# The low half of the next expert's weights: from one GpSimd instruction in unit 0 to three VectorE instructions in unit 1

## The edit

GpSimd's subtraction in unit 0 is gone. VectorE does it instead in unit 1 of every expert but the last, one matrix (128x512) after each of the chunks 0, 1 and 2, behind what it does for the chunk; in chunk 2 that is after term. The third piece counts w_split. So that unit 1 can be told apart in the program, experts 1 to 6 now write out units 0 to 2, and the loop has two passes (units 3 to 6). ScalarE's w_hi stays in unit 0.

```diff
             with eng.Fori(0, E // 2 - 1) as pair:
                 for step in (1, 2):
                     start(pair * 2 + step, step % 2)
-                    units(pair * 2 + step, step % 2, 1)
+                    units(pair * 2 + step, step % 2, 3)
...
+            def low_weights(e, par, i):
+
+                if i == 0:
+                    ve.wait_ge(w_hi_done, e + 2)
+                ins = ve.tensor_tensor(w_lo[:, 1 - par, i], raw_w[:, 1 - par, i], w_hi[:, 1 - par, i].bitcast(F32),
+                                       ALU.subtract)
+                if i == 2:
+                    ins.then_inc(w_split, 1)
+
             def unit(e, par, t, d):
                 for j in range(FT):
                     times(e, t, j)
...
                     if is_first_expert(e):
                         next(last_steps, None)
+                    if isinstance(t, int) and t == 1 and j < 3 and not is_last(e):
+                        low_weights(e, par, j)
...
                 if isinstance(t, int) and t == 0:
                     if not is_first(e, t):
                         add(e - 1, NU - 1)
-                    if not is_last(e):
-
-                        gp.wait_ge(w_hi_done, e + 2)
-                        gp.tensor_tensor(w_lo[:, 1 - par], raw_w[:, 1 - par], w_hi[:, 1 - par].bitcast(F32),
-                                         ALU.subtract).then_inc(w_split, 1)
                 else:
                     add(e, t - 1)
```

## The computation

```python
x = hidden_states                                   # layernorm of the attention block's output
g = jnp.einsum('bsh,ehf->ebsf', x, w_gate)          # w_gate, w_up: 8 x 128 x 512
u = jnp.einsum('bsh,ehf->ebsf', x, w_up)
h = jax.nn.silu(g) * u
expert_out = jnp.einsum('ebsf,efh->ebsh', h, w_down)    # w_down: 8 x 512 x 128
out = jnp.einsum('ebsh,bse->bsh', expert_out, cw)       # cw: router weight of each token and expert
```

## Baseline

| what | value |
|---|---|
| time, median of 3 runs (range) | 1004.45 us (1003.81 to 1004.58) |
| span of the profiled execution | 1003.0 us |
| TensorE (PE) busy | 893.7 us, 89% of the span |
| VectorE (DVE) busy | 711.2 us, 71% |
| ScalarE (ACT) busy | 613.4 us, 61% |
| GpSimd (POOL) busy | 235.1 us, 23% |
| h_lo on VectorE, 256 times | 853 ns mean |
| w_lo on GpSimd in the experts, 7 times | 3477 ns median |
| TensorE idle before down's third matmul, until h_lo | 22.3 us in all |

### Its profile

How to read it: one execution, slowest core, us unless ns; L and a number is a source line. 1 busy time by engine, 2 the same in 40 slices (tenths; PEclk the granted TensorE clock), 3 DMA queues, 4 the chain that set the end, 5 groups by cost and what they waited for, 6 DMA issues and landing times. The chain is left out here.

```text
span 1003.0 us, 16663 instructions
## 1 busy us (share of the span) xinstructions
PE 893.7 (89%) x4803; PEld 563.1 (56%) x4803; DVE 711.2 (71%) x1624; ACT 613.4 (61%) x945; POOL 235.1 (23%) x294
## 2 busy tenths in 40 slices
PE   2499899999989988898899999999999999999990
PEld 1224333343333326676677777777777777777760
DVE  7765867869677564786677777677777677777882
ACT  2298988979889884354455555455454555555662
POOL 7233030220303003111211212112112112111665
PEclk9599999999999999899899999999999999999995
DMA  5000000000000004501410410401602402300001
GB/s 162 1 1 1 1 0 0 0 0 0 0 0 0 1 4 72 77 1 34 95 41 1 76 40 9 88 18 19 96 0 30 85 0 39 44 0 1 22 21 42
DMA packets 49103, 28.15 MB, mean 28 GB/s; under 512 B 1328, under 2 KB 47024, under 8 KB 49072
## 3 DMA queue, kind: packets, MB, share of 16 engines
q1 hardware_dynamic: 49072, 27.77, 14.5%
HBM read 25.54 MB, written 2.23 MB: 28 GB/s over the span
## 5 line engine op out<-in xcount | busy, mean ns | idle before, releaser
L1272 ACT ACTIVATE act_g<-gate 128x512 f32<-128x512 f32 x256 | 152.9, 597 | 281.4 <-PE up L1208 281.2
L1340 DVE TENSOR_TENSOR h<-act_g,up 128x512 f32<-128x512 f32 x256 | 175.7, 686 | 157.9 <-ACT act_g L1272 157.5
L522 ACT ACTIVATE probs<-scores 128x1024 f32<-128x1024 f32 x256 | 252.4, 1029 | 45.7 <-PE scores L375 44.0
L1347 DVE TENSOR_TENSOR h_lo<-h,h_hi 128x512 fp32r<-128x512 f32 x256 | 218.5, 853 | 0.0
L1434 POOL TENSOR_TENSOR acc<-acc,term 128x512 f32 (+1 forms) x56 | 72.5, 1294 | 417.8 <-DVE term L1361 417.8
L1279 ACT ACTIVATE h_hi<-h 128x512 fp32r<-128x512 f32 x256 | 160.0, 625 | 3.2 <-DVE h L1340 3.2
L389 PE MATMUL pv<-probs,V 128*32 128x512 f32 x1024 | 137.6, 610 | 0.0
L1222 PE MATMUL down<-h_lo,w_hi 128*128 128x512 f32 x256 | 108.9, 425 | 23.0 <-DVE h_lo L1347 22.3
L375 PE MATMUL scores<-QK 64*128 64x512 bf16 x512 | 100.2, 389 | 11.1 <-ACT probs L522 8.7
L375 PEld LDWEIGHTS scores<-QK 64*128 64x128 bf16 x512 | 25.0, 92 | 150.4 <-ACT probs L522 92.0
L1222 PE MATMUL down<-h_hi,w_hi 128*128 128x512 f32 x256 | 104.2, 407 | 3.8 <-ACT h_hi L1279 3.8
(11 more groups left out here) (126 smaller groups left out, 1139.0 us busy)
## 6 DMA issues: line engine op xcount, KB each, us to landing
cwb<-expert_weights SPq DMA_DIRECT2D x6, 2048.0 KB, 29.4
cwb<-expert_weights SPq DMA_DIRECT2D x2, 1792.0 KB, 35.5
x_all<-in_x SPq DMA_DIRECT2D x8, 256.0 KB, 4.1
raw_w<-in_w_gate SPq DMA_DIRECT2D x8, 256.0 KB, 28.1
raw_w<-in_w_up SPq DMA_DIRECT2D x8, 256.0 KB, 11.4
raw_w<-in_w_down SPq DMA_DIRECT2D x8, 256.0 KB, 10.1
out<-res SPq DMA_DIRECT2D x8, 256.0 KB, 2.3
cwb<-expert_weights SPq DMA_DIRECT2D x2, 256.0 KB, 7.4
```

What stands on the lines that cost most here:

```text
L522: act.activation(probs[:, n % 2, c * 2 * T:(c + 1) * 2 * T], S[half % 2][:], ACT.Exp, bias=1.0, scale=SCALE).then_inc(probs_ready, 1)
L1272: act.activation(act_g[:, j % 2], G[j % 2][:], ACT.Silu).then_inc(silu_done, 1)
L1340: ve.tensor_tensor(h[:, j], act_g[:, j % 2], U[j % 2][:], ALU.mult).then_inc(h_done, 1)
L1347: ve.tensor_tensor(h_lo[:, j], h[:, j], h_hi[:, j].bitcast(F32), ALU.subtract).then_inc(lo_done, 1)
```

## Timing with the edit

The kernel now needs 1.6% less time.

The changed kernel takes 988.10 us (median of 4 runs, 987.57 to 988.44), beside 1004.13 us (1003.77 to 1004.58) for the kernel before: a ratio of 0.984, 95% interval 0.983 to 0.986, or 16.0 us less.

A forecast was written before the change was run, and what follows sets the result against it. In the experts TensorE was taken to set the pace, its last-ending wait being for VectorE's h_lo. Terms: 1004.5 - 22 (excess removed) + 4 (pieces added) + 1 (expert 0), about 988 us; range 983 to 996 us.

The forecast's parts named there:

- The cause: Unit 0: VectorE's h_lo seems shut out while GpSimd subtracts for w_lo, ending 0.55 us after it; TensorE idles 2.31 us.
- What was removed: Crossings between experts: an excess of 3.1 us each, 22 us over seven, nearly all removed by the change.
- 1 us back for expert 0: Expert 0, where the last attention row still runs on VectorE, may give back less, say 1 us.
- The clock: Just after TensorE's 2.31 us idle time in unit 0, its granted clock is 0.51, the 1.2 GHz level.
- What was added: VectorE's three pieces, about 0.7 us each: the third delays h and h_lo; 0.6 us a crossing, 4 us in all.
- The loop: Longer straight code against one loop pass less, taken as nothing.
- The way to slower: Pieces delay h over several chunks, TensorE's waits end in 1.2 GHz: 3.6 us a crossing, 1008 us; slower by over 0.2%: 0.03.
- a milder form: On TensorE, a new wait of about 0.7 us with a clock drop behind it of some 1.6 us: about 998 us.

## Afterwards

### Why the prediction was right, and which of its terms were off

The forecast was 988 us, faster; the kernel takes 988.1 us, 16.0 us less.

**The cause.** The forecast said that VectorE's h_lo is shut out while GpSimd subtracts, and the runs bear it out. GpSimd's one subtraction of 128x1536, which reads SBUF, shut out VectorE's h_lo = h - h_hi, which also has both operands in SBUF. At 625.06 in the trace before, GpSimd began its 3.47 us; the h_lo that began at 626.10 ended 0.55 us after it and took 2.98 us, where it takes 0.69 us alone. The h = silu x up just before it, whose operand up is in PSUM, ran beside the same GpSimd instruction in its usual 0.69 us:

```profile
625.50 0.69 DVE L1340 TENSOR_TENSOR h<-act_g,up 128x512 f32<-128x512 f32 x1 [0.64 <-ACT act_g L1272]
```

TensorE's third matmul of down needs that h_lo, and its weight load waited 2.31 us. What shows this to be the cause: GpSimd's same work cut into three instructions, nothing else changed, gave 989.7 us, 14.1 us less than the kernel before; GpSimd busy for 4.2 us at that place with fills that read nothing, and most of w_lo of experts 2 to 7 left out, gave 985.7 us, with h_lo at 0.69 us beside them; and the new loop alone (experts 1 to 6 write out three units, not one), with GpSimd's subtraction as before, gave 1003.4 us beside 1003.8, with h_lo still at 2.99 us. The Trainium skill, SBUF — State Buffer, section "Who interferes with whom", says that a VectorE instruction with two SBUF inputs contends with a GpSimd instruction that reads SBUF, not with one that only writes it. The Trainium skill, SBUF — State Buffer, section "SBUF: two separate sides", says that whichever of the two starts first has the shared ports for its whole instruction. The traces agree with both: the fills (h_lo 0.69 us), the three shorter subtractions (h_lo 0.81 and 1.79 us, not 2.98), and the other direction, GpSimd's acc at 1.68 us and not 1.30 when a w_lo piece of VectorE had begun just before it.

**What was removed: forecast 21 us, measured 18 to 20.** The forecast took 3.1 us for each of the seven places where GpSimd makes w_lo, 22 us, and gave 1 us back for expert 0. Five of them lie in the crossings into experts 2 to 6 (a crossing is the time from an expert's last term to the first term of the next). These took 11.3 us before in the mean and 8.52 after, 2.8 us less each. All units of experts 1 to 6 together took 14.5 us more before than in the kernel with fills, which has the same loop; 14.0 of them are in these five crossings. The other two places were unlike the rest. The w_lo that GpSimd made in expert 0 shut h_lo out for 3.05 us as well and yet cost nothing, since the next term had to wait for the router weights' DMA anyway. VectorE's timeline of the kernel before, then of after:

```profile
402.52 0.69 DVE L1361 TENSOR_TENSOR term<-down,cwb 128x512 f32<-128x512 f32 x1 [4.62 <-DMA cwb<-expert_weights]
```

```profile
402.90 0.69 DVE L1361 TENSOR_TENSOR term<-down,cwb 128x512 f32<-128x512 f32 x1 [6.80 <-DMA cwb<-expert_weights]
```

VectorE's idle time begins 1.8 us sooner after the change, and the wait is 2.2 us longer. The crossing into expert 1 gave the most, 4.9 us (14.90 to 9.98 us). There ScalarE's w_hi first waits for the load of the raw weights (3.3 us before, 3.8 us after), and before the change the shut-out came on top of that, with a granted clock of 0.50 from 484 to 488 us; after the change it was 1.00 all through the crossing. Expert 0's eight units together gave 5.5 us, 88.5 to 83.0. Not all of that need be the change's: with the new loop alone, which leaves expert 0 as it was, they took 86.3 us, so by these traces it is 3.2 to 5.5 us. How much is due to the DMAs, which fall differently each time (the crossing into expert 1 took 12.66 us in the kernel with fills), the runs don't separate.

**The clock.** The forecast showed one crossing, behind which the granted clock was 0.51, the 1.2 GHz level. That isn't so behind each of them. Windows of the kernel before, behind the waits for h_lo of 2.30 us that ended at 558 and of 2.33 us that ended at 772 (PEclk is the third number from the end):

```profile
560.00:562.00 2.00, 2.00 (x11) 1.62 (x10) 1.26 (x3) 1.12 (x2) 0.00 (x0) 1.00 0.50 82
...
774.00:776.00 2.00, 2.00 (x6) 1.61 (x5) 0.28 (x1) 0.91 (x2) 0.00 (x0) 0.50 0.62 64
```

Of the five crossings into experts 2 to 6 two kept the full clock and took 10.64 us each, and three lost it and took 11.56 to 11.94 us. So the shut-out itself cost 2.1 us a crossing, and the three with the lower clock cost about 1.1 us more. The forecast's sum held because it took the mean over three experts. After the change no wait for h_lo from 495 us on is over 0.74 us, and the granted clock of the 405 us from there is 1.00 against 0.99.

**What was added: forecast 4 us, measured about 2.6.** The mechanism was the one forecast for VectorE's three pieces of w_lo: the first two pieces fit in VectorE's idle time, the third comes behind term and delays h and h_lo. The size was off. With the pieces cut to 4 columns the units that hold them take 8.50 us, with whole pieces 8.88, so 0.4 us a crossing in place of 0.6, and experts 1 to 6 take 2.6 us less. By the medians of these two kernels, 984.9 and 988.1 us, it is 3.2. TensorE's wait for h_lo was already there (0.36 us, for acc also shuts h_lo out) and grew to 0.71 us.

**The loop: forecast nothing, measured nothing in the time, by two parts that cancel.** Three units written out and one loop pass less, tried alone, took 1.1 us from experts 1 to 6 (427.2 to 426.1). The kernels with this longer program have about 1.1 us more between the span and the time of a run (1.85 us for the kernel before, 2.98 in the mean for the changed one). This is part of why the two profiled spans differ by 18.8 us and the medians by 16.0. Another part is that the changed kernel's profiled run has the shortest span of its four (984.2 us, the others 984.9 to 985.8). The rest can be the spread of the runs: further runs of the kernel before went from 1001.5 to 1006.6 us.

**The sum.** 14.5 us removed in experts 1 to 6 and 3.2 to 5.5 in expert 0, 2.6 us for the pieces and 1.1 us outside the span added, 1.1 us given by the loop: 15.1 to 17.4 us less, where 16.0 was measured and 17 forecast (22 - 4 - 1). That the forecast came within 0.1 us of the time is luck: it was rounded from 987.5, and what it took off was 1 to 3 us too much and what it added 1.4 us too much, which in part cancel.

**The way to slower.** The forecast named one: VectorE's own pieces delay h over several chunks until the clock falls again, for 1008 us, or in a milder form a new wait of about 0.7 us with a clock drop behind it, for 998 us. The new wait came, 0.70 to 0.74 us long, but no clock drop behind it. Even one VectorE instruction of 1.75 us in place of the three pieces gave waits of 0.77 to 0.89 us in experts 2 to 6 and 988.6 us in all. VectorE sits idle for about 0.8 us in a chunk without term, and in that trace it was idle again less than 5 us after the long instruction began.

### What to carry to other kernels

An instruction of an engine that is busy a fifth of the time can hold up another engine for its whole length; look for a few instructions of the other engine that take several times their usual time (here 2.98 us against 0.69), and for what runs beside them. The length of the one instruction that holds the ports is what the other waits for: cutting it in three on the same engine gave 14 of the 16 us, without moving any work. Price an edit's side effects (here the loop's new shape) by themselves before reading the rest from two traces, since a small gain in the same unit hides a small cost; and look at a part that the edit leaves alone (here expert 0 under the new loop alone, which moved by 2.2 us) before counting its change as the edit's.

### What the runs showed of the hardware that was not expected

- The two engines take turns even when GpSimd's instructions follow each other without a gap: with three subtractions in a row an h_lo took 0.81 us behind the first and another 1.79 us beside the last, and GpSimd's three took 4.26 us instead of 3.47.
- The h_lo that is shut out ends 0.55 us after GpSimd's instruction (at 629.08 and 628.53 in the trace before), less than its 0.69 us alone.
- The same wait of TensorE's weight load, 2.28 to 2.33 us, was followed by the 1.2 GHz level in three crossings of one execution and not in two others. What decides it wasn't tried.
- Kernels with the longer program spend 2.1 to 3.8 us outside the span, those with the shorter one 1.8 to 1.9 us, whatever else was changed in them. The reason wasn't tried.
